# Graph attention layer on one core: the low half of the attention output is made before VectorE's wait for the scores, and the last row scale of a step is split in two around it

## The chip, the cores and the metric

One Trainium2 chip, one of its cores. The metric is the device time of one execution in microseconds. A core has TensorE (PE; its weight loads are shown apart, as PEld), VectorE (DVE), ScalarE (ACT), GpSimd (POOL) and SyncE (SP, which issues the DMAs here). Each engine works through its own instructions in order, and they meet through semaphores alone.

## The reference, cut to what matters

64 graphs of 128 nodes, hidden size 384, 12 heads of 32, all in float32:

```python
q = (x @ Wq.T).reshape(B, N, 12, 32); k = ...; v = (x @ Wv.T + bv)...
a = einsum('bnhd,bmhd->bhnm', q, k) * 384**-0.5 + adj[:, None]
a = where(all(a == 0, axis=-1)[..., None], -inf, a)
a = nan_to_num(softmax(a, axis=-1))
o = einsum('bhnm,bmhd->bnhd', a, v).reshape(B, N, 384)
out = layernorm(x + o @ Wo.T + bo)          # eps 1e-5
```

A row whose logits are all zero gives zero probabilities. That is why a row's scale is the inverse of its sum of exponentials only where the largest absolute logit is above zero.

## The kernel before

**Tiling.** Four graphs make a group, so there are 16 groups. The 12 heads are three chunks of four. A group is worked in three steps s = 0, 1, 2, one for each chunk; I call them the first, second and third step of a group. A *unit* u is one graph and one chunk (four heads), twelve to a group: units 4s to 4s+3 belong to step s. Groups 2 to 14 run in a hardware loop (`Fori`) on every engine; groups 0, 1 and 15 are written out on their own.

**Precision.** A product that has to be close to float32 is made of three passes over a rounded high half and the low half that is left: `xT_hi`, `xT_lo`, `w_hi`, `w_lo`, `oT_hi`, `oT_lo`. The attention output of a chunk, transposed, arrives in the PSUM bank `ps_oT`. ScalarE rounds it into `oT_hi` (`round_oT`, L333), and VectorE then subtracts to get `oT_lo` (`low_oT`, L438). Both are inputs of the output projection, much later.

**One step on each engine.** The order is written out by hand.

- TensorE: `values` (L690) of the chunk two steps back, `scores` of this step (L669), a first half of projections (in the first step `project_qk`, L633; in the second `project_v`, L643), a wait until *all* logits of this step are made, `transposes` of the step before (L678), and a second half of projections. The wait is there because the transposes write into the PSUM banks `ps_scores` out of which VectorE reads the scores.
- VectorE: waits for the scores (`logits_waits`, L408; in the first step for the negated adjacency as well), then in the first two steps `low_oT` of the chunk two steps back, then `minus_logits` of the step's four units (L415: 16 instructions, each with a read of its accumulator, `neg_max`). Each unit then gets `absolute_max` (L423) and `scale_of_rows`: a reciprocal of the sums (L429), which waits for ScalarE's exponentials, and one small `scalar_tensor_tensor` (L433), which makes `row_scale`. Copies of v, the residuals and the layer norm stand between them.
- ScalarE: `round_oT`, the exponentials of the four units (L310), and copies of q and k (L320) and of the transposed probabilities (L326). In the first step, `round_oT` stands ahead of everything else.
- GpSimd: multiplies each unit's probabilities by `row_scale` (`scale`, L258) as soon as that is there, and adds bo to the rows (L248). After the scale of a group's last unit, which stands at the end of the third step, it computes the layer norm's inverse deviation (L284).

VectorE's wait and `low_oT`, with which a step begins, and `scale_of_rows`, with which it ends, are these lines:

```python
if cur:
    logits_waits(g, s)
w = chunk_of(g, s - 2, prev, cur)
if w and s < 2:
    low_oT(*w)
...
if cur and (nxt or s == 0):
    scale_of_rows(g, GB * s + 3)
```

Of the kernel before, what the change touches and what calls it, by code (L numbers as in the profile page):

```python
# [14 lines left out]
GB = 4  # L15


def graph_attention(nc, x, xT, adj, wqT, wkT, wvT, woT, bv, bo, out):
# [6 lines left out]
    UNITS = NC * GB  # L25
# [3 lines left out]
    A_RING, E_RING, PT_RING = 4, 12, 4  # L29
# [4 lines left out]
    with ctx:  # L34
# [104 lines left out]
        def at(g, a_group, i):  # L139

            return g * a_group + (i + 1)

        def chunk_of(g, s, prev, cur):

            if s < 0:
                return (g - 1, s + STEPS) if prev else None
            return (g, s) if cur else None
# [4 lines left out]
        def oT_slot(g, c):  # L152

            return NC + c if c < 2 and known(g, GROUPS - 1) else c
# [217 lines left out]
        def _(dve):  # L372
# [34 lines left out]
            def logits_waits(g, s):  # L407
                dve.wait_ge(scores_done, at(g, STEPS, s))  # L408
                if s == 0:
                    dve.wait_ge(neg_adj_done, at(g, GB, GB - 1))  # L410
# [12 lines left out]
                nc.vector.tensor_reduce(abs_max[:, u % E_RING], neg_logits[:, u % A_RING], AX_X, ALU.max,  # L423
                                        apply_absolute_value=True).then_inc(abs_done, 1)

            def scale_of_rows(g, u):
                r = u % E_RING
                dve.wait_ge(exp_done, at(g, UNITS, u))
                nc.vector.reciprocal(inv_sum[:, r], exp_sum[:, r]).then_inc(inv_done, 1)  # L429
                dve.wait_ge(inv_done, at(g, UNITS, u))  # L430
                dve.wait_ge(abs_done, at(g, UNITS, u))

                nc.vector.scalar_tensor_tensor(out=row_scale[:, r], in0=abs_max[:, r], scalar=0.0,  # L433
                                               in1=inv_sum[:, r], op0=ALU.is_gt, op1=ALU.mult).then_inc(row_scale_done, 1)

            def low_oT(g, c):
                dve.wait_ge(oT_hi_done, at(g, STEPS, c))
                nc.vector.tensor_tensor(oT_lo[:, oT_slot(g, c)], ps_oT[:], oT_hi[:, oT_slot(g, c)].bitcast(F32), ALU.subtract) \  # L438
                    .then_inc(oT_lo_done, 1)
# [67 lines left out]
            def last_third_step(g):  # L507

                logits_waits(g, 2)
                for j in range(GB):  # L510
                    minus_logits(g, UNITS - GB + j)
                    if j == 0:
                        scale_of_rows(g, UNITS - GB - 1)
                for b in (0, 1):
                    residual(g - 1, b, ps_proj[OUT_BANK[b]])
                    absolute_max(g, UNITS - GB + b)
                    scale_of_rows(g, UNITS - GB + b)
                low_oT(g, 0)
                absolute_max(g, UNITS - 2)
                absolute_max(g, UNITS - 1)  # L520
                residual(g - 1, 2, ps_proj[OUT_BANK[2]])
                scale_of_rows(g, UNITS - 2)
                scale_of_rows(g, UNITS - 1)
                residual(g - 1, 3, ps_proj[OUT_BANK[3]])

            def end(g):

                low_oT(g, 1)
                for b in range(GB):
                    statistics(g - 1, b, y)  # L530
                for b in range(GB):
                    mean_and_variance(g - 1, b)
                var_plus_eps(g - 1, 0, GB, var_eps_done)
                low_oT(g, 2)
                dve.wait_ge(inv_std_done, at(g - 1, 1, 0))
                for b in range(GB):
                    normalise(b, y)
                last_layer_norms(g)

            def body(g, prev2, prev, cur, nxt):  # L540
                if prev and not cur:
                    end(g - 1)
                    return
                for s in range(STEPS):
                    if cur and not nxt and s == 2:
                        last_third_step(g)
                        continue
                    if cur:
                        logits_waits(g, s)
                    w = chunk_of(g, s - 2, prev, cur)  # L550
                    if w and s < 2:
                        low_oT(*w)
                    if prev and cur and s == 2:
                        residual(g - 1, 0, ps_proj[OUT_BANK[0]])
                    if cur:
                        for j in range(GB):
                            minus_logits(g, GB * s + j)
                    if cur and s == 1:
                        v_copy(g, 0, prev)
                        v_copy(g, 1, prev)  # L560
                    if prev and cur and s == 2:
                        residual(g - 1, 1, ps_proj[OUT_BANK[1]])
                        residual(g - 1, 2, ps_proj[OUT_BANK[2]])
                    if cur:
                        absolute_max(g, GB * s)
                        scale_of_rows(g, GB * s)
                    if cur and s == 1:
                        v_copy(g, 2, prev)
                    if prev and cur and s == 2:
                        residual(g - 1, 3, ps_proj[OUT_BANK[3]])  # L570
                    if cur:
                        absolute_max(g, GB * s + 1)
                        scale_of_rows(g, GB * s + 1)
                    if w and s == 2:
                        low_oT(*w)
                    if prev and cur and s == 2:
                        for b in range(GB):
                            statistics(g - 1, b, y)
                    if prev2 and s == 0:
                        dve.wait_ge(inv_std_done, at(g - 2, 1, 0))  # L580
                        for b in range(GB):
                            normalise(b, y)
                    if cur and not prev and s:
                        for j in range(GB):
                            first_probs_T(GB * (s - 1) + j)
                    if cur:
                        absolute_max(g, GB * s + 2)
                        absolute_max(g, GB * s + 3)
                    if prev and cur and s == 2:
                        for b in range(GB):  # L590
                            mean_and_variance(g - 1, b)
                        var_plus_eps(g - 1, 0, GB, var_eps_done)
                    if cur and s == 1:
                        v_copy(g, 3, prev)
                    if cur:
                        scale_of_rows(g, GB * s + 2)
                    if nxt and cur and s == 1:
                        for kc in range(NC):
                            round_xT(g + 1, kc)
                    if cur and (nxt or s == 0):  # L600
                        scale_of_rows(g, GB * s + 3)
            bodies(dve, body)

        @block.tensor
# [215 lines left out]
```

## Time and profile before

| | us |
|---|---|
| median of 3 runs | 628.87 (628.2 to 629.17) |
| the profiled execution | 629.19 |
| its span | 627.4 |
| PE busy | 608.1 (97%) |
| DVE busy | 566.1 (90%) |
| ACT busy | 469.5 (75%) |
| POOL busy | 373.8 (60%) |

The span runs from the first to the last recorded instruction of the profiled execution; 1.79 us of that execution lie around it. A busy share is an average over the whole span. The ends of matmuls are modelled, so for TensorE the *starts* of instructions are the surer numbers.

### The profile page before, as it was taken

The numbers are of one execution on the slowest core, as the hardware profiler recorded it, in microseconds if no ns is written. First come the engines' busy times: TensorE is split into PE (matmuls) and PEld (weight loads), VectorE is DVE, ScalarE is ACT, GpSimd is POOL, SyncE is SP. The second block draws the span as 40 slices with busy tenths as digits, with TensorE's granted clock in tenths as the row PEclk, the third lists the DMA queues.
The fourth block names the chain that finished last, engine by engine and source line by source line (L and its number), as shares of the span: only waits on it lengthen the run. The fifth ranks groups of instructions, "written<-read, shape, count | busy, mean of one in ns | idle before, by whom it ended". The sixth has DMA issues, their size and how long they took to land.

```text
span 627.4 us, 19014 instructions
## 1 busy us (share of the span) xinstructions
PE 608.1 (97%) x5856; PEld 531.1 (85%) x5856; DVE 566.1 (90%) x2562; ACT 469.5 (75%) x1869; POOL 373.8 (60%) x392
## 2 busy tenths in 40 slices
PE   6979999999999999999999999999999999999995
PEld 4867989889798897989889898897989889898894
DVE  5787998989989899898989989999898989989896
ACT  3947688777877878688777876878688777876891
POOL 3566474665837467474665837567474675837751
PEclk9979999999999999999999999999999999999998
DMA  8210031210313103031220313103031220312102
GB/s 283 79 50 19 3 118 53 101 67 0 117 50 117 50 14 135 18 117 50 98 70 0 117 50 117 50 9 135 23 117 50 92 75 0 117 50 102 52 2 100
DMA packets 30694, 44.97 MB, mean 72 GB/s; under 512 B 1232, under 2 KB 28368, under 8 KB 30672
## 3 DMA queue, kind: packets, MB, share of 16 engines
q1 hardware_dynamic: 30672, 44.70, 20.7%
q8 instruction: 11, 0.18, 0.1%
q14 instruction: 11, 0.09, 0.0%
HBM read 32.11 MB, written 12.58 MB: 71 GB/s over the span
## 4 chain that ended last, share of the span: by engine, by line
PE 91%; DVE 3%; ACT 1%; DMA 1%; SPq 1%; issue 1%; POOLq 0%; POOL 0%; DVEq 0%
PE ps_proj L633 30%; PE ps_proj L653 16%; PE ps_proj L643 15%; PE ps_scores L678 13%; PE ps_scores L669 8%; PE ps_oT L690 8%; DMA wo_raw<-in_woT 1%; DVE neg_logits L415 1%; ACT probs L310 1%; DVE probs_T L460 1%; DVE abs_max L423 0%; SPq L181 0%; DVE v L447 0%; SPq L192 0%; SPq L186 0%
## 5 line engine op out<-in xcount | busy, mean ns | idle before, releaser
L310 ACT ACTIVATE probs<-neg_logits,neg_max 128x128 f32<-128x128 f32 x768 | 300.4, 403 | 117.4 <-DVE neg_max L415 117.4
L258 POOL TENSOR_TENSOR probs<-probs,row_scale 128x512 f32<-128x512 f32 x192 | 205.4, 1070 | 228.9 <-DVE row_scale L433 223.1
L415 DVE CUSTOM_DVE_ANT_0 neg_logits<-ps_scores,neg_adj 128x128 f32<-128x128 f32 x768 | 165.6, 286 | 3.9 <-PE ps_scores L669 3.6
L310 ACT ACTIVATION_READ_ACCUMULATOR probs<-neg_logits,neg_max 128x1 f32 x768 | 153.5, 200 | 0.0
L423 DVE TENSOR_REDUCE abs_max<-neg_logits 128x4 f32<-128x512 f32 x192 | 126.0, 677 | 0.0
L326 ACT COPY probs_T<-ps_scores 128x512 f32<-128x512 f32 x184 | 94.2, 600 | 8.1 <-PE ps_scores L678 8.0
L678 PE MATMUL ps_scores<-ident,probs 128*128 128x128 f32 x768 | 92.5, 273 | 0.9
L678 PEld LDWEIGHTS ps_scores<-ident,probs 128*128 128x128 f32 x768 | 85.3, 141 | 8.8 <-issue 6.6
L433 DVE SCALAR_TENSOR_TENSOR row_scale<-abs_max,inv_sum 128x4 f32<-128x4 f32 x192 | 61.3, 319 | 6.6
L653 PE MATMUL ps_proj<-wo_hi,oT_hi 128*128 128x384 f32 x189 | 65.9, 349 | 0.0
L653 PE MATMUL ps_proj<-wo_hi,oT_lo 128*128 128x384 f32 x189 | 64.0, 338 | 0.0
L653 PE MATMUL ps_proj<-wo_lo,oT_hi 128*128 128x384 f32 x189 | 64.0, 338 | 0.0
L415 DVE DVE_READ_ACCUMULATOR2_ANT neg_max<- 128x1 f32 x768 | 63.9, 83 | 0.0
L248 POOL TENSOR_TENSOR x_rows<-x_rows,bo_rows 128x384 f32<-128x384 f32 x60 | 58.9, 1012 | 0.0
L669 PE MATMUL ps_scores<-k_sb,q_sb 32*128 32x128 f32 x1536 | 57.2, 286 | 0.7 <-ACT q_sb L320 0.7
L690 PE MATMUL ps_oT<-probs_T,v 128*32 128x128 f32 x1536 | 52.7, 279 | 4.8 <-DVE v L447 3.1
L669 PEld LDWEIGHTS ps_scores<-k_sb,q_sb 32*128 32x128 f32 x1536 | 48.0, 189 | 10.8 <-issue 9.7
L272 POOL TENSOR_TENSOR xT_lo<-xT_raw,xT_hi 128x512 fp32r<-128x512 f32 x45 | 57.1, 1297 | 0.0
L690 PEld LDWEIGHTS ps_oT<-probs_T,v 128*32 128x32 f32 x1536 | 39.7, 111 | 20.2 <-issue 18.0
L438 DVE TENSOR_TENSOR oT_lo<-ps_oT,oT_hi 128x512 fp32r<-128x512 f32 x48 | 33.0, 688 | 17.9 <-PE ps_scores L669 16.3
L429 DVE RECIPROCAL inv_sum<-exp_sum 128x4 f32<-128x4 f32 x192 | 32.6, 170 | 16.2 <-ACT probs L310 16.1
L643 PE MATMUL ps_proj<-wv_hi,xT_hi 128*128 128x384 f32 x192 | 46.8, 352 | 0.0
(70 smaller groups left out, 1050.1 us busy)
## 6 DMA issues: line engine op xcount, KB each, us to landing
xT_raw<-in_xT SPq DMA_DIRECT2D x15, 768.0 KB, 5.5
x_rows<-in_x SPq DMA_DIRECT2D x15, 768.0 KB, 4.5
out<-y SPq DMA_DIRECT2D x15, 768.0 KB, 3.6
adj_raw<-in_adj SPq DMA_DIRECT2D x16, 256.0 KB, 3.6
xT_raw<-in_xT SPq DMA_DIRECT2D x3, 256.0 KB, 4.0
x_last<-in_x SPq DMA_DIRECT2D x1, 768.0 KB, 6.0
out<-y_last SPq DMA_DIRECT2D x4, 192.0 KB, 2.0
wv_raw<-in_wvT SPq DMA_DIRECT2D x1, 576.0 KB, 7.0
```

Source lines behind the costliest of these rows:

```text
L258: nc.gpsimd.tensor_tensor(e, e, row_scale[:, u % E_RING].unsqueeze(2).to_broadcast([P, HC, N]), ALU.mult).then_inc(probs_scaled, 1)
L310: last = nc.scalar.activation(probs[:, r, h], neg_logits[:, u % A_RING, h], ACT.Exp, scale=-1.0, bias=neg_max[:, r, h:h + 1], accum_out=ex ...
L326: nc.scalar.copy(probs_T[:, u % PT_RING].rearrange("p h n -> p (h n)"), ps_scores[u % GB][:]) \
L415: last = nc.vector.tensor_tensor_reduce(out=neg_logits[:, u % A_RING, h], in0=ps_scores[h][:, b * N:(b + 1) * N], in1=neg_adj[:, b], scale ...
L423: nc.vector.tensor_reduce(abs_max[:, u % E_RING], neg_logits[:, u % A_RING], AX_X, ALU.max, apply_absolute_value=True).then_inc(abs_done, 1)
L433: nc.vector.scalar_tensor_tensor(out=row_scale[:, r], in0=abs_max[:, r], scalar=0.0, in1=inv_sum[:, r], op0=ALU.is_gt, op1=ALU.mult).then_ ...
L633: last = pe.matmul(ps_proj[QK_BANK[i]][:], parts[n][0][:, kc, cols], parts[n][1][:, kc], start=(n == 0 and kc == 0), stop=(n == 2 and kc = ...
L643: last = pe.matmul(ps_proj[V_BANK[b]][:, 0:HID], x_part[:, kc, nodes], w_part[:, kc], start=(n == 0 and kc == 0), stop=(n == 2 and kc == N ...
L653: last = pe.matmul(bank[:, 0:HID], o_part[:, oT_slot(g, kc), nodes], w_part[:, kc], start=(kc == 0 and n == 0), stop=(kc == NC - 1 and n = ...
L669: last = pe.matmul(ps_scores[h][:, nodes], q_sb[head, c, nodes], k_sb[head, c, nodes], start=True, stop=True)
L678: last = pe.transpose(ps_scores[b][:, h * N:(h + 1) * N], probs[:, u % E_RING, h], ident[:])
L690: last = pe.matmul(ps_oT[h * HD:(h + 1) * HD, b * N:(b + 1) * N], v[:, b, ch:ch + HD], probs_T[:, b, h], start=True, stop=True)
```

## The change

`scale_of_rows` is divided into `inverse_of_sums` (the wait for the exponentials and the reciprocal) and `masked_inverse` (the small `scalar_tensor_tensor` that gives `row_scale`). In the first and second step of a group, `low_oT` now stands ahead of `logits_waits`. For the last unit of the third step and of the first step, the reciprocal stays at the end of its step; its `masked_inverse` moves into the following step, behind `low_oT` and the wait for the scores and ahead of `minus_logits`. The last unit of the second step keeps both parts together. No instruction is added or taken out, and the other engines' programs are untouched.

```diff
-            def scale_of_rows(g, u):
+            def inverse_of_sums(g, u):
                 r = u % E_RING
                 dve.wait_ge(exp_done, at(g, UNITS, u))
                 nc.vector.reciprocal(inv_sum[:, r], exp_sum[:, r]).then_inc(inv_done, 1)
+
+            def masked_inverse(g, u):
+                r = u % E_RING
                 dve.wait_ge(inv_done, at(g, UNITS, u))
                 dve.wait_ge(abs_done, at(g, UNITS, u))
 
                 nc.vector.scalar_tensor_tensor(out=row_scale[:, r], in0=abs_max[:, r], scalar=0.0,
                                                in1=inv_sum[:, r], op0=ALU.is_gt, op1=ALU.mult).then_inc(row_scale_done, 1)
+
+            def scale_of_rows(g, u):
+                inverse_of_sums(g, u)
+                masked_inverse(g, u)
...
-                    if cur:
-                        logits_waits(g, s)
                     w = chunk_of(g, s - 2, prev, cur)
                     if w and s < 2:
                         low_oT(*w)
+                    if cur:
+                        logits_waits(g, s)
+                    if cur and s < 2 and (prev or s):
+                        masked_inverse(*((g, GB - 1) if s else (g - 1, UNITS - 1)))
...
-                    if cur and (nxt or s == 0):
+                    if cur and (s == 0 or s == 2):
+                        inverse_of_sums(g, GB * s + 3)
+                    if cur and nxt and s == 1:
                         scale_of_rows(g, GB * s + 3)
```

## Rows read from the trace of the kernel before

**Rows 1.** The page: span, busy time, the chain that ended last by engine.

```profile
span 627.4 us, 19014 instructions
...
PE 608.1 (97%) x5856; PEld 531.1 (85%) x5856; DVE 566.1 (90%) x2562; ACT 469.5 (75%) x1869; POOL 373.8 (60%) x392
...
PE 91%; DVE 3%; ACT 1%; DMA 1%; SPq 1%; issue 1%; POOLq 0%; POOL 0%; DVEq 0%
```

**Rows 2.** Waits, 64 to 554 us: engine, line, releaser: us in total, times, longest.

```profile
PEld ps_scores L678 <- issue: 6.6, 13, 0.5
```

**Rows 3.** Windows, TensorE, first steps: looped group, group 15, group 1: length, busy, granted clock.

```profile
313.24:325.98 12.74, 12.67 (x120) 1.00 0.19 69
577.00:589.46 12.46, 12.46 (x120) 1.00 0.18 64
49.55:62.21 12.66, 12.65 (x120) 1.00 0.07 20
```

**Rows 4.** Timeline, TensorE, a looped group's first step: start, duration, engine, line.

```profile
313.24 1.17 PE L669 MATMUL ps_scores<-k_sb,q_sb 32*128 32x128 f32 x32
...
317.95 0.86 PE L633 MATMUL ps_proj<-xT_lo,wq_hi 128*128 128x512 f32 x3
318.88 1.96 PE L678 MATMUL ps_scores<-ident,probs 128*128 128x128 f32 x16
...
318.88 1.73 PEld L678 LDWEIGHTS ps_scores<-ident,probs 128*128 128x128 f32 x16 [0.51 <-issue]
```

**Rows 5.** Timeline, VectorE, the same step.

```profile
313.21 0.17 DVE L429 RECIPROCAL inv_sum<-exp_sum 128x4 f32<-128x4 f32 x1
313.41 1.02 DVE L433 SCALAR_TENSOR_TENSOR row_scale<-abs_max,inv_sum 128x4 f32<-128x4 f32 x1
314.69 0.69 DVE L438 TENSOR_TENSOR oT_lo<-ps_oT,oT_hi 128x512 fp32r<-128x512 f32 x1 [0.26 <-PE ps_scores L669]
315.30 0.28 DVE L415 CUSTOM_DVE_ANT_0 neg_logits<-ps_scores,neg_adj 128x128 f32<-128x128 f32 x1
...
318.67 0.08 DVE L415 DVE_READ_ACCUMULATOR2_ANT neg_max<- 128x1 f32 x1
```

**Rows 6.** Timeline, ScalarE and GpSimd, the same step.

```profile
313.37 0.59 ACT L333 CAST oT_hi<-ps_oT 128x512 fp32r<-128x512 f32 x1 [0.42 <-PE ps_oT L690]
...
313.37 2.18 POOL L258 TENSOR_TENSOR probs<-probs,row_scale 128x512 f32<-128x512 f32 x2 [1.66 <-DVE row_scale L433]
```

**Rows 7.** One line's instructions: duration ns min/median/max, L433 and L438.

```profile
L433 DVE SCALAR_TENSOR_TENSOR row_scale<-abs_max,inv_sum x192: 161/164/1018, 18.7 to 610.2; 128x4 f32<-128x4 f32 x192
...
L438 DVE TENSOR_TENSOR oT_lo<-ps_oT,oT_hi x48: 678/691/693, 45.4 to 615.5; 128x512 fp32r<-128x512 f32 x48
```

**Rows 8.** Timeline, end of the run: VectorE's `low_oT` released by ScalarE.

```profile
614.90 0.59 ACT L333 CAST oT_hi<-ps_oT 128x512 fp32r<-128x512 f32 x1 [1.95 <-PE ps_oT L690]
...
615.52 0.69 DVE L438 TENSOR_TENSOR oT_lo<-ps_oT,oT_hi 128x512 fp32r<-128x512 f32 x1 [1.57 <-ACT oT_hi L333]
```

**Rows 9.** Timeline, group 15's first step: VectorE's `low_oT`, TensorE's transposes.

```profile
578.24 0.69 DVE L438 TENSOR_TENSOR oT_lo<-ps_oT,oT_hi 128x512 fp32r<-128x512 f32 x1
...
582.41 1.92 PE L678 MATMUL ps_scores<-ident,probs 128*128 128x128 f32 x16
```

**Rows 10.** Timeline, a looped group's second step: how it begins.

```profile
325.98 1.17 PE L669 MATMUL ps_scores<-k_sb,q_sb 32*128 32x128 f32 x32
...
325.94 0.18 DVE L429 RECIPROCAL inv_sum<-exp_sum 128x4 f32<-128x4 f32 x1 [0.60 <-ACT probs L310]
...
327.31 0.69 DVE L438 TENSOR_TENSOR oT_lo<-ps_oT,oT_hi 128x512 fp32r<-128x512 f32 x1 [0.84 <-PE ps_scores L669]
...
326.26 0.60 ACT L333 CAST oT_hi<-ps_oT 128x512 fp32r<-128x512 f32 x1
```

**Rows 11.** Timeline, one group earlier, second step: last logits, first transposes.

```profile
293.61 0.08 DVE L415 DVE_READ_ACCUMULATOR2_ANT neg_max<- 128x1 f32 x1
...
294.02 1.84 PEld L678 LDWEIGHTS ps_scores<-ident,probs 128*128 128x128 f32 x16
```

## The prediction

> **What bounds the kernel now.** I read the page first. TensorE is busy for 97% of the span and makes up 91% of the chain that ended last [rows 1], so an edit on VectorE can only win time in which TensorE waits for VectorE. The share of 90% for VectorE says nothing by itself. The next view is the list of waits over the looped groups: the reader should look for a wait that comes once per group. There is one at the transposes (L678): 13 gaps ahead of their first weight load, 6.6 us in total, 0.51 us each [rows 2]. It carries the label "issue", which names no releaser, so the timeline has to say whose it is.
>
> The third view is TensorE's timeline in a looped group's first step. The last three passes of project_qk start at 317.95 and passes of this kind follow each other every 0.70 us or so; the transposes would start at 318.65 and start at 318.88 [rows 4]. VectorE's last read of the maxima in this step begins at 318.67 and ends at 318.75 [rows 5], 0.13 us before. So this step ends with TensorE waiting for the logits.
>
> The fourth view prices it, by whole windows from one scores to the next. The first step takes 12.74 us in a looped group, 12.66 us in group 1, and 12.46 us in group 15, with the clock granted in full in all three [rows 3]. The three windows hold the same 120 recorded matmuls. In group 15 VectorE starts low_oT 1.24 us after the first scores matmul (578.24 less 577.00), in a looped group 1.45 us after it (314.69 less 313.24), and the transposes of group 15 start 5.41 us after the scores (582.41 less 577.00) against 5.64 us [rows 3, 4, 5, 9]. TensorE's gap follows VectorE's start. The wait is thus worth 12.74 - 12.46 = 0.28 us in each of the 13 looped groups, 12.66 - 12.46 = 0.20 us in group 1, and nothing in group 15.
>
> In the second step there is a reserve instead: the last read ends at 293.69 and the first weight load comes at 294.02, without a gap [rows 11], so 0.33 us less some 0.1 us for the semaphore are spare. The third step is not touched by the edit, except that its last row scale is parted.
>
> **The change in the first step of a group.** Today VectorE's order is: reciprocal of unit 11 (313.21), its scalar_tensor_tensor (313.41, 1.02 us long), low_oT at 314.69, first logits at 315.30 [rows 5]. Two things are lost there.
>
> First, the scalar_tensor_tensor takes 0.16 us at best (minimum 161, median 164 ns) and 1.02 us here [rows 5, 7]. It ends at 314.43. GpSimd's first scale of a pair of 2.18 us began at 313.37, so it ended near 314.4 [rows 6]: the small instruction stood until GpSimd was done. That is how this case shows the two engines excluding each other. low_oT is not subject to it: it ran at 314.69 inside GpSimd's second scale (to 315.55), in 0.69 us, and over all 48 of them it took 678 to 693 ns [rows 5, 6, 7].
>
> Second, low_oT itself is 0.61 us ahead of the first logits (315.30 - 314.69), though its input is old.
>
> After the edit, with TensorE's and ScalarE's start of the step as they are:
> - The reciprocal is done at 313.38. ScalarE finishes oT_hi at 313.37 + 0.59 = 313.96 [rows 5, 6]. At the end of the run low_oT starts 0.03 us after such a cast (615.52 against 615.49) [rows 8]. So low_oT starts at 314.0 and the next instruction can start 0.61 us later, at 314.6.
> - The loop's jump and its waits lie between the reciprocal and low_oT, in the 0.6 us during which VectorE waits for ScalarE anyhow. Today they come behind the late scalar_tensor_tensor, where 0.26 us pass before low_oT [rows 5].
> - The scores end at 314.41 (313.24 + 1.17), and in the second step VectorE answers 0.16 us behind that modelled end (327.31 against 327.15) [rows 4, 10]. So they are seen by 314.57, before low_oT is through. No waiting is left there.
> - The moved scalar_tensor_tensor starts at 314.6. GpSimd has ended its scale of unit 10 at 314.4 and has nothing to do but wait for this very row scale, so nothing holds it up. It holds the queue for about 0.1 us: bounds are 0 (if it fits under the waits) and its whole 0.16 us; I take 0.1.
> - First logits at 314.7 instead of 315.3: VectorE is 0.6 us earlier (0.5 to 0.7).
>
> To leave no stall, TensorE's weight load has to come earlier by between 0.28 us (the stall of the window) and 0.51 us (the whole gap ahead of the load) [rows 2, 3]; I take 0.4. The 0.6 us cover even the upper bound. So the whole stall goes, and what VectorE gains beyond it buys nothing, since TensorE is then at its own pace. That is the value of group 15, 12.46 us.
>
> **Second step.** Reciprocal of unit 3 at 325.94, low_oT at 327.31; oT_hi ends at 326.86, after the scores have begun at 325.98 [rows 10]. ScalarE is fed by the logits of the first step, so it moves forward with them. Even if it didn't, low_oT could start at 326.9 and be through at 327.5, and logits follow at 327.6 instead of 327.9: 0.3 us earlier. TensorE has no gap here, so this is worth nothing; it only adds to a reserve.
>
> **What is delayed.** GpSimd gets the row scales of units 11 and 3 later than now: unit 11's at 314.8 instead of 314.43, unit 3's at about 327.2 instead of 326.5. Behind unit 11 in its queue stand its scale, the inverse deviation, four additions of bo and the scales of the next units. The transposes of unit 11 come at the end of that step's set, those of unit 3 in the second step's set, by which time GpSimd has long been through (in the first step a set begins 5.64 us after its scores [rows 4]; one scale is half of 2.18 us [rows 6]). Delays of half a microsecond are small against these. No queue of SP and no DMA is passed. VectorE's chain at the end of the first step has 0.60 us of idle before the reciprocal of unit 3 [rows 10]; a less lucky meeting with GpSimd (up to 0.85 us, 1.018 less 0.164 [rows 7]) eats the 0.6 us won plus a part of that, and then still meets the second step's reserve.
>
> **The sum.** Looped groups: 13 x 0.28 = 3.64 us. Group 1: 0.20 us. Group 0 has no low_oT at these places, and its moved row scale stands where it stood, next to the same wait: 0 (0.1 us either way). Group 15: 0. The third steps: 0. Together 3.84 us. The profiled execution of 629.19 us would be 625.35 us, its span 623.6 us. It lies 0.32 us above the median of the runs, 628.87 us, so the forecast for the median is 628.87 - 3.84 = **625.0 us**, 0.6% faster.
>
> Both ends of the uncertain terms: if VectorE gained only half of what I take (0.3 us), the weight load would still be 0.1 us late in 14 groups, and 3.84 - 1.4 = 2.4 us would be won: 626.5 us. If the gap of 0.51 us before the weight load were the true price, 6.6 us in the loop would go [rows 2]: 622.2 us. I take the windows, since they hold the whole step and not one modelled gap.
>
> **Rivals.**
>
> A. *The wait only changes its releaser, or the gap isn't VectorE's.* For it: the trace labels the gap "issue"; TensorE works in a loop in these 13 groups and outside it in group 15. Against: group 1 isn't in the loop either and has a stall of 0.20 us, and the gap begins to close only as VectorE starts earlier. Time: 628.9 us.
>
> B. *The moved scalar_tensor_tensor meets GpSimd at its new place: slower.* It stands directly ahead of the logits now, where every delay is TensorE's. Place: 314.6. Price: if it has to wait for a whole GpSimd instruction, 1.02 us as in [rows 5], the first logits come at about 315.7 instead of 315.3, and the 0.4 us are added in 14 groups: 628.87 + 5.6 = 634.5 us. It decides from the point where GpSimd's scale of unit 10 ends later than 314.6, that is 0.2 us later than now. Against: that scale is started by unit 10's row scale, which the edit leaves alone, and behind it GpSimd has no work that it could begin.
>
> The Trainium skill, page "SBUF — State Buffer", section "Who interferes with whom", has the rule behind B: a VectorE instruction with two SBUF inputs and a GpSimd instruction that reads SBUF shut each other out for the whole of whichever starts first, while a VectorE instruction with at most one SBUF input is free of it. The trace agrees with both halves: 1.02 us for the row scale beside a GpSimd scale, 0.69 us for low_oT (one input in PSUM) beside the next one. By that rule alone every place next to a GpSimd instruction would be a risk; what it would cost here is rival B's 634.5 us.
>
> C. *More than the windows show is won:* the gap of 0.51 us before the load is all real. 622.2 us.
>
> **Chances.** Forecast, with its partial form: 0.76. A: 0.13. B: 0.08. C: 0.03. A measurement of this kernel can tell about 0.2% from no change, 1.26 us, so the line for "faster" is 627.6 us: forecast and C are faster (0.79), A is the same (0.13), B slower (0.08). The range goes from 623.8 us (a fifth more gained in each group and half a microsecond of scatter) to 628.4 us: it holds the forecast down to its weakest form and the lower part of A. Left out are B, C and the rest of A, 0.2.
>
> **What would show it.** In the trace after: the windows of the first step in looped groups at 12.46 to 12.5 us; the row of L678 with 13 gaps of "issue" gone; low_oT released by ScalarE's oT_hi in first steps, near 0.8 us after the scores' start; the first logits 1.5 us after the scores' start instead of 2.06; and the row scale of unit 11 at 0.16 us. The prediction is wrong if the logits are early and the gap stays (A), or if the moved row scale lasts about 1 us in many groups (B), or if a new gap on TensorE of some tenths appears in the second step.

## The result, and the profile after

The changed kernel takes 625.52 us (median of 6 runs, 625.23 to 626.17) against 628.9 us for the kernel before beside it. The ratio is 0.9943, with a 95% interval of 0.9931 to 0.9955: faster, by 3.4 us. On another occasion it was 625.53 us and 0.9940 (0.9927 to 0.9954). Forecast were 625.0 us, a range of 623.8 to 628.4 us, and "faster" with 0.79.

The page of the changed kernel; columns as in [rows 1]. Lines from 433 of the old file on have moved by 3 to 11: L436 is the row scale, L445 low_oT, L680 the scores, L689 the transposes, L701 the values.

```profile
span 623.9 us, 19025 instructions
...
PE 605.3 (97%) x5856; PEld 532.4 (85%) x5856; DVE 561.4 (90%) x2562; ACT 469.7 (75%) x1869; POOL 372.3 (60%) x392
```

The waits from 64 to 551 us, which stand against [rows 2]:

```profile
DVE oT_lo L445 <- ACT oT_hi L333: 18.9, 26, 1.0
ACT probs_T L326 <- PE ps_scores L689: 13.0, 13, 1.0
```

The 13 gaps ahead of the transposes' first weight load are gone. low_oT is released by ScalarE 26 times, where the scores released it before. ScalarE now waits 1.0 us for the transposes in each group instead of 0.5, which costs nothing: the windows below show that TensorE doesn't wait for it.

The windows of the first step, scores to scores, looped group, group 15 and group 1, against [rows 3]:

```profile
311.78:324.25 12.47, 12.47 (x121) 1.00 0.18 63
573.58:586.04 12.46, 12.46 (x120) 1.00 0.15 53
49.98:62.45 12.47, 12.47 (x121) 1.00 0.07 20
```

All three now take what group 15's took before, so I call 12.46 to 12.47 us TensorE's own pace: 0.27 us less in the looped group, 0.19 us less in group 1, nothing less in group 15. VectorE's and TensorE's timelines in that step, against [rows 4, 5], and GpSimd's, against [rows 6]:

```profile
311.75 0.17 DVE L429 RECIPROCAL inv_sum<-exp_sum 128x4 f32<-128x4 f32 x1
312.54 0.69 DVE L445 TENSOR_TENSOR oT_lo<-ps_oT,oT_hi 128x512 fp32r<-128x512 f32 x1 [0.62 <-ACT oT_hi L333]
313.28 0.16 DVE L436 SCALAR_TENSOR_TENSOR row_scale<-abs_max,inv_sum 128x4 f32<-128x4 f32 x1
313.36 0.29 DVE L415 CUSTOM_DVE_ANT_0 neg_logits<-ps_scores,neg_adj 128x128 f32<-128x128 f32 x1
...
311.78 1.17 PE L680 MATMUL ps_scores<-k_sb,q_sb 32*128 32x128 f32 x32
...
317.19 1.91 PE L689 MATMUL ps_scores<-ident,probs 128*128 128x128 f32 x16
...
311.91 1.04 POOL L258 TENSOR_TENSOR probs<-probs,row_scale 128x512 f32<-128x512 f32 x1 [1.67 <-DVE row_scale L436]
313.53 1.04 POOL L258 TENSOR_TENSOR probs<-probs,row_scale 128x512 f32<-128x512 f32 x1 [0.57 <-DVE row_scale L436]
```

low_oT begins 0.76 us after the scores' start, as forecast. The row scale lasts 0.16 us. The first logits come at 1.58 us instead of 2.06, so 0.48 us earlier, where 0.6 (0.5 to 0.7) was forecast: after low_oT, whose follower could start at 313.15, the scores still had to be waited for until 313.28. The transposes start 5.41 us after the scores instead of 5.64.

**Where the 3.5 us of span come from.** From group 1's scores to group 15's it was 577.00 - 49.55 = 527.45 us and is 573.58 - 49.98 = 523.60 us: 3.85 us less, against 3.84 in the forecast's sum. The second trace of the changed kernel and those of experiments 3, 4, 5, 7 and 9 have 523.6 us here as well. What lies behind group 15's scores is 0.08 us shorter (50.32 for 50.40). But group 1's scores begin 0.43 us later, and that takes the rest. 0.26 us of this are there at group 0's second step, before any edited instruction has run. That part is scatter: over the 13 traces of this document group 0's second step begins anywhere from 23.17 to 24.55 us, and two traces of one and the same kernel (experiment 3) have 23.30 and 24.55. The other part is in the next stretch (values of group 0's third step, before and after):

```profile
23.45 1.17 PE L669 MATMUL ps_scores<-k_sb,q_sb 32*128 32x128 f32 x32
...
35.98 1.94 PE L690 MATMUL ps_oT<-probs_T,v 128*32 128x128 f32 x32 [3.14 <-DVE v L447]
```

```profile
23.71 1.17 PE L680 MATMUL ps_scores<-k_sb,q_sb 32*128 32x128 f32 x32
...
36.42 1.93 PE L701 MATMUL ps_oT<-probs_T,v 128*32 128x128 f32 x32 [3.31 <-DVE v L454]
```

12.53 us before, 12.71 us after: TensorE waits for VectorE here, and VectorE is 0.18 us later.

### The profile page after: what moved, and what is told of

It reads as the page before. It is cut to its first block, busy times and chain, and to the rows that moved or that the text cites. A ratio compares the mean times of both kernels' runs of the same rounds, so it can differ in the third digit from the quotient of the medians.

```text
span 623.9 us, 19025 instructions
## 1 busy us (share of the span) xinstructions
PE 605.3 (97%) x5856; PEld 532.4 (85%) x5856; DVE 561.4 (90%) x2562; ACT 469.7 (75%) x1869; POOL 372.3 (60%) x392
## 4 chain that ended last, share of the span: by engine, by line
PE 91%; DVE 3%; ACT 1%; DMA 1%; SPq 1%; issue 1%; POOLq 0%; POOL 0%; DVEq 0%
PE ps_proj L644 30%; PE ps_proj L664 16%; PE ps_proj L654 16%; PE ps_scores L689 13%; PE ps_scores L680 8%; PE ps_oT L701 8%; DMA wo_raw<-in_woT 1%; DVE neg_logits L415 1%; ACT probs L310 1%; DVE probs_T L467 1%; DVE abs_max L423 0%; SPq L181 0%; DVE v L454 0%; SPq L192 0%; SPq L186 0%
## 5 line engine op out<-in xcount | busy, mean ns | idle before, releaser
L689 PE MATMUL ps_scores<-ident,probs 128*128 128x128 f32 x768 | 91.6, 272 | 0.0
L689 PEld LDWEIGHTS ps_scores<-ident,probs 128*128 128x128 f32 x768 | 86.6, 141 | 3.5 <-DVE neg_max L415 0.2
L680 PE MATMUL ps_scores<-k_sb,q_sb 32*128 32x128 f32 x1536 | 57.2, 286 | 0.7 <-ACT q_sb L320 0.7
L701 PE MATMUL ps_oT<-probs_T,v 128*32 128x128 f32 x1536 | 52.7, 279 | 4.9 <-DVE v L454 3.3
L680 PEld LDWEIGHTS ps_scores<-k_sb,q_sb 32*128 32x128 f32 x1536 | 48.0, 189 | 10.8 <-issue 9.7
L701 PEld LDWEIGHTS ps_oT<-probs_T,v 128*32 128x32 f32 x1536 | 39.7, 111 | 20.4 <-issue 18.2
L445 DVE TENSOR_TENSOR oT_lo<-ps_oT,oT_hi 128x512 fp32r<-128x512 f32 x48 | 33.0, 688 | 23.1 <-ACT oT_hi L333 23.1
L436 DVE SCALAR_TENSOR_TENSOR row_scale<-abs_max,inv_sum 128x4 f32<-128x4 f32 x192 | 45.4, 236 | 6.3
L496 DVE TENSOR_SCALAR y<-y,mean_var,inv_std 128x384 f32<-128x384 f32 x60 | 46.0, 826 | 0.0
```

Source lines behind the costliest of these rows:

```text
L680: last = pe.matmul(ps_scores[h][:, nodes], q_sb[head, c, nodes], k_sb[head, c, nodes], start=True, stop=True)
L689: last = pe.transpose(ps_scores[b][:, h * N:(h + 1) * N], probs[:, u % E_RING, h], ident[:])
L701: last = pe.matmul(ps_oT[h * HD:(h + 1) * HD, b * N:(b + 1) * N], v[:, b, ch:ch + HD], probs_T[:, b, h], start=True, stop=True)
```

## Experiments

In all of them t is the time since the start of the scores in a looped group's first step, and the window is that step's, to the next scores. Each kernel ran against the kernel before on its chip.

**1. low_oT ahead, row scales whole.** From the kernel before:

```diff
-                    if cur:
-                        logits_waits(g, s)
                     w = chunk_of(g, s - 2, prev, cur)
                     if w and s < 2:
                         low_oT(*w)
+                    if cur:
+                        logits_waits(g, s)
+                    if w and s < 2:
+                        nc.vector.reciprocal(spare[:], halves[:]).then_inc(spare_done, 1)
```

`halves` is a small tile of constants, and nothing reads `spare` or waits for `spare_done`.

> The changed kernel with the parting undone: low_oT stands ahead of the waits for the scores in the first and second step, each row scale is again made whole at the end of its step. A reciprocal of four constants (about 0.1 us of queue, like the moved row scale) carries the wait behind low_oT. Theory (both halves are needed: low_oT can only use the wait for the scores if nothing that GpSimd can hold up, and no jump of the loop, stands ahead of it): unit 11's row scale still lasts about 1 us, low_oT starts near 1.45 us after the first scores matmul of a looped first step as in the kernel before, logits near 2.15 us, the window of that step stays at 12.74 us or grows to 12.85; 628.9 to 630.3 us. Rival (moving low_oT is what wins, the parting is an ornament): window at 12.47 us, 625.3 us.

Measured: 625.28 us, ratio 0.9941 (0.9927 to 0.9955). My theory was wrong and the rival right. VectorE's timeline (scores from 311.24) and the window:

```profile
311.46 1.02 DVE L437 SCALAR_TENSOR_TENSOR row_scale<-abs_max,inv_sum 128x4 f32<-128x4 f32 x1
312.40 0.68 DVE L442 TENSOR_TENSOR oT_lo<-ps_oT,oT_hi 128x512 fp32r<-128x512 f32 x1
313.00 0.16 DVE L558 RECIPROCAL spare<-halves 128x4 f32<-128x4 f32 x1
313.08 0.25 DVE L419 CUSTOM_DVE_ANT_0 neg_logits<-ps_scores,neg_adj 128x128 f32<-128x128 f32 x1
```

```profile
311.24:323.74 12.50, 12.50 (x120) 1.00 0.22 76
```

The row scale is held up for its 1.02 us as before and is through at t = 1.24. low_oT follows without a gap (its row begins at t = 1.16; two such rows overlap by some 0.08 us), without the 0.26 us that I had given to the loop's jump. The logits come at t = 1.84, and that is early enough for TensorE but for 0.03 us.

**2. Row scales parted, low_oT behind the waits.** From the changed kernel:

```diff
-                    if w and s < 2:
-                        low_oT(*w)
                     if cur:
                         logits_waits(g, s)
+                    if w and s < 2:
+                        low_oT(*w)
```

> The changed kernel with low_oT put back behind the waits for the scores; row scales parted as in the change. Theory: the scores are seen about 1.3 us after their first matmul, low_oT takes 0.61 us of queue and the moved row scale 0.1 us, so the logits start at 2.0 to 2.06 us after the scores, as in the kernel before (2.06): window of the looped first step 12.70 to 12.74 us, 628.2 to 629.0 us. Rival (the 1 us of the blocked row scale was the loss, low_oT's place is an ornament): logits at 1.5 us, 625.5 us.

Measured: 630.58 us, ratio 1.0022 (1.0012 to 1.0032): not the same as before but slower. Scores from 313.54:

```profile
314.99 0.69 DVE L445 TENSOR_TENSOR oT_lo<-ps_oT,oT_hi 128x512 fp32r<-128x512 f32 x1 [1.32 <-PE ps_scores L680]
315.60 0.15 DVE L436 SCALAR_TENSOR_TENSOR row_scale<-abs_max,inv_sum 128x4 f32<-128x4 f32 x1
315.67 0.28 DVE L415 CUSTOM_DVE_ANT_0 neg_logits<-ps_scores,neg_adj 128x128 f32<-128x128 f32 x1
```

```profile
313.54:326.35 12.81, 12.67 (x120) 1.00 0.15 54
```

low_oT starts at t = 1.45 with an idle engine ahead of it, exactly where it started before with a held-up row scale ahead of it. So in the loop the held-up row scale had cost nothing: it lay wholly in the wait for the scores. Taken out of there and put behind it, it costs its 0.07 us, 13 times in the loop (0.9 us), and group 0's 0.18 us.

Group 15 of the kernel before had said so already: its row scale is held up for 1.02 us too, and its window is the short one, 12.46 us.

```profile
577.17 1.02 DVE L433 SCALAR_TENSOR_TENSOR row_scale<-abs_max,inv_sum 128x4 f32<-128x4 f32 x1
```

Group 1 is the exception. There the row scale starts 0.35 us later against the scores (t = 0.52) and ends at t = 1.54, and it, not the scores, released low_oT. Group 1 before, and in this experiment:

```profile
51.01 0.68 DVE L438 TENSOR_TENSOR oT_lo<-ps_oT,oT_hi 128x512 fp32r<-128x512 f32 x1
```

```profile
50.81 0.69 DVE L445 TENSOR_TENSOR oT_lo<-ps_oT,oT_hi 128x512 fp32r<-128x512 f32 x1 [0.75 <-PE ps_scores L680]
```

That is t = 1.46 before and 1.24 with the row scale out of the way (scores from 49.57), and the window of group 1 falls from 12.66 to 12.53 us although the row scale's 0.07 us now stand ahead of the logits.

**3. Group 0's row scale whole.** From the changed kernel:

```diff
-                    if cur and s < 2 and (prev or s):
+                    if prev and cur and s < 2:
                         masked_inverse(*((g, GB - 1) if s else (g - 1, UNITS - 1)))
...
-                    if cur and (s == 0 or s == 2):
+                    if cur and ((s == 0 and prev) or s == 2):
                         inverse_of_sums(g, GB * s + 3)
-                    if cur and nxt and s == 1:
+                    if cur and ((nxt and s == 1) or (s == 0 and not prev)):
                         scale_of_rows(g, GB * s + 3)
```

> The changed kernel, but in group 0 the row scale of the first step's last unit is whole and at the end of its step, as before the change; all else as changed. Theory: in group 0, where TensorE waits for VectorE at the values, the moved row scale costs about 0.2 us (first logits of the second step 1.91 us after the scores instead of 1.72), so the values of group 0's third step come 0.2 us earlier against its second step's scores: 625.3 us, 0.2 us below the changed kernel. Rival (the 0.2 us are scatter of the start): no difference in that distance.

> The kernel with the parting left out in group 0 only, beside the changed one on the same chip: 0.2 us below it if the 0.19 us found in group 0's third step reach the end, less than the comparison can tell; the distance from the scores of group 0's second step to the values of its third is 12.51 to 12.53 us against 12.71.

> The changed kernel once more, on the same chip and against the same runs of before as the others: 0.9945 of the time before, 625.4 us; the window of the looped first step 12.47 us; first scores of group 0's second step to its values in the third 12.71 us.

Measured: 624.74 us, ratio 0.9936 (0.9921 to 0.9951); the second time 625.94 us, 0.9944 (0.9930 to 0.9958), beside 625.53 us and 0.9940 for the changed kernel. As total times the two can't be told apart. The trace can:

```profile
23.30 1.17 PE L680 MATMUL ps_scores<-k_sb,q_sb 32*128 32x128 f32 x32
...
35.81 1.08 PE L701 MATMUL ps_oT<-probs_T,v 128*32 128x128 f32 x32 [3.12 <-DVE v L454]
```

12.51 us. The distance is 12.51 to 12.53 us in every trace with the whole row scale there (before, 3 twice, 1, 6 and 9) and 12.70 to 12.72 us in every one with the parted one (the changed kernel twice, 2, 4, 5, 7 and 8). So the parting costs 0.18 us in group 0. It isn't only the instruction's own time; VectorE's rows in the kernel before and in the changed one:

```profile
24.79 0.16 DVE L433 SCALAR_TENSOR_TENSOR row_scale<-abs_max,inv_sum 128x4 f32<-128x4 f32 x1
25.17 0.29 DVE L415 CUSTOM_DVE_ANT_0 neg_logits<-ps_scores,neg_adj 128x128 f32<-128x128 f32 x1 [0.22 <-issue]
```

```profile
25.11 0.17 DVE L436 SCALAR_TENSOR_TENSOR row_scale<-abs_max,inv_sum 128x4 f32<-128x4 f32 x1
25.62 0.29 DVE L415 CUSTOM_DVE_ANT_0 neg_logits<-ps_scores,neg_adj 128x128 f32<-128x128 f32 x1 [0.35 <-issue]
```

From row scale to logits it is 0.38 us there and 0.51 us here, with idle time marked "issue", where in the loop it is 0.08 us. What that idle time is stays open.

**4. low_oT behind the logits.** From the changed kernel:

```diff
-                    if w and s < 2:
-                        low_oT(*w)
...
                             minus_logits(g, GB * s + j)
+                    if w and s < 2:
+                        low_oT(*w)
```

> The changed kernel, but low_oT stands behind minus_logits in the first and second step instead of ahead of the waits. Theory (only the time of the logits counts, not what VectorE does in its wait): logits at 1.35 to 1.45 us after the scores, window of the looped first step 12.46 us, 625.2 to 625.8 us, the same as the changed kernel. Rival (VectorE's time is short elsewhere, so that 0.6 us put back behind the logits come out somewhere): above 626.5 us, with a gap on TensorE in the second step.

Measured: 625.65 us, ratio 0.9945 (0.9932 to 0.9959); window and logits (scores from 310.42):

```profile
310.42:322.88 12.46, 12.46 (x120) 1.00 0.17 59
```

```profile
311.94 0.17 DVE L436 SCALAR_TENSOR_TENSOR row_scale<-abs_max,inv_sum 128x4 f32<-128x4 f32 x1 [1.38 <-PE ps_scores L680]
312.02 0.29 DVE L415 CUSTOM_DVE_ANT_0 neg_logits<-ps_scores,neg_adj 128x128 f32<-128x128 f32 x1
```

The window is the expected one and the theory holds, though the logits come at t = 1.60 and not at 1.35 to 1.45. low_oT need not be hidden in the wait; it must only be out of the way of the logits. VectorE has 0.6 us for it later on: the second step's window stays at 11.92 us.

**5. The power ahead of the last scale.** On GpSimd, from the changed kernel:

```diff
+                        if prev and cur and s == 2 and j == 3:
+                            pool.wait_ge(var_eps_done, at(g - 1, 1, 0))
+                            nc.gpsimd.tensor_tensor(inv_std[:], var_eps[:], neg_half[:], ALU.pow)...
                         if cur:
                             scale(g, GB * s + j)
...
-                        if prev and cur and s == 2 and j == 3:
-                            pool.wait_ge(var_eps_done, at(g - 1, 1, 0))
-                            nc.gpsimd.tensor_tensor(inv_std[:], var_eps[:], neg_half[:], ALU.pow)...
```

> The changed kernel, but on GpSimd the power that gives the layer norm's inverse deviation (1.02 us, it reads SBUF) stands ahead of the scale of a group's last unit instead of behind it, so that GpSimd is at work when VectorE issues the moved row scale of unit 11. Theory (rival B's mechanism is real and only GpSimd's idleness keeps it away): the power runs from about 1.2 to 2.2 us after the scores' start, the row scale issued at 1.50 us lasts until then (about 0.7 us instead of 0.16), first logits at 2.25 us; the runs so far put the window of a looped first step at 12.47 us up to logits at 1.8 us and one for one above that (2.06: 12.74; 2.13: 12.81), so it becomes 12.9 us in 14 groups: 631.8 us (630.5 to 633). Rival (the two engines don't exclude each other; the long row scales had another cause): row scale 0.16 us, window 12.47 us, 625.5 us.

Measured: 631.82 us, ratio 1.0042 (1.0028 to 1.0056), the very time that I expected, and for another reason. Only the rows show that. VectorE and GpSimd in the loop (scores from 311.07), and TensorE and its granted clock in the last group:

```profile
312.57 0.16 DVE L436 SCALAR_TENSOR_TENSOR row_scale<-abs_max,inv_sum 128x4 f32<-128x4 f32 x1
...
312.20 1.02 POOL L277 TENSOR_TENSOR inv_std<-var_eps,neg_half 128x4 f32<-128x4 f32 x1
...
612.01 0.65 PE L689 MATMUL ps_scores<-ident,probs 128*128 128x128 f32 x4 [4.38 <-POOL probs L258]
```

```profile
614.00:616.00 2.00, 2.00 (x24) 0.50 0.00 0
```

The row scale ran inside the power's span and wasn't held up; the window stayed at 12.47 us. The same holds in all 14 groups. The time was lost once, in the last group, where the variance comes only after the whole third step: the power, and the last scale behind it, waited for that, and TensorE waited 4.4 us for the last scale. After this wait TensorE's granted clock was 0.50 for some 3 us, which took time as well. From group 15's first scores to the end it took 56.4 us instead of 50.3. That the sum came out right is luck: my edit had made a new wait that I had not looked for.

**6. The kernel before, scores waited for last.**

```diff
             def logits_waits(g, s):
-                dve.wait_ge(scores_done, at(g, STEPS, s))
                 if s == 0:
                     dve.wait_ge(neg_adj_done, at(g, GB, GB - 1))
+                dve.wait_ge(scores_done, at(g, STEPS, s))
...
+                    w = chunk_of(g, s - 2, prev, cur)
+                    if w and s < 2:
+                        dve.wait_ge(oT_hi_done, at(w[0], STEPS, w[1]))
                     if cur:
                         logits_waits(g, s)
-                    w = chunk_of(g, s - 2, prev, cur)
                     if w and s < 2:
-                        low_oT(*w)
+                        low_oT(*w, wait=False)
```

> The kernel before the change, with the same instructions in the same order; only VectorE's waits at the start of a step are turned round: oT_hi and (first step) the negated adjacency first, both long there, the scores last. Theory (the 0.26 us between the end of the blocked row scale and low_oT in a looped first step are the answer to the scores and to the waits that stand behind that one, each some 0.06 to 0.1 us, and not the loop's jump): low_oT starts at 1.33 us instead of 1.45 us after the scores, logits at 1.94 us, window 12.62 us: 1.6 us less, 627.3 us. Rival (the loop's jump or the release of the scores itself is all of it): low_oT stays at 1.45 us, 628.9 us.

Measured: 626.72 us, ratio 0.9956 (0.9943 to 0.9970). No instruction moved or went. Scores from 311.80:

```profile
311.98 1.01 DVE L433 SCALAR_TENSOR_TENSOR row_scale<-abs_max,inv_sum 128x4 f32<-128x4 f32 x1
313.05 0.69 DVE L439 TENSOR_TENSOR oT_lo<-ps_oT,oT_hi 128x512 fp32r<-128x512 f32 x1
313.65 0.28 DVE L415 CUSTOM_DVE_ANT_0 neg_logits<-ps_scores,neg_adj 128x128 f32<-128x128 f32 x1
```

```profile
311.80:324.33 12.53, 12.53 (x120) 1.00 0.21 74
```

low_oT starts at t = 1.25, 0.20 us earlier than before and 0.06 us behind the end of the held-up row scale. Two waits that had long been satisfied, standing *behind* the one that releases last, had cost those 0.20 us. I expected 0.12. In the looped second step, where one such wait stood behind, low_oT starts 0.09 us earlier (t = 1.24 instead of 1.33).

This holds in the hardware loop only. In the groups that are written out low_oT started at t = 1.24 with the old order, and with the new one it starts later. Group 15's first step (scores from 574.07), against 578.24 less 577.00 in the kernel before:

```profile
575.41 0.69 DVE L439 TENSOR_TENSOR oT_lo<-ps_oT,oT_hi 128x512 fp32r<-128x512 f32 x1 [0.15 <-PE ps_scores L672]
```

That is t = 1.34, and the window there grows from 12.46 to 12.56 us. In the second steps of groups 1 and 15 it is 1.31 instead of 1.24, and the first logits of group 0's first step come at 1.36 instead of 1.24, in experiment 9 too. Why the two kinds of group differ stays open.

**7 and 8. A memset (7) or a streaming addition (8) on GpSimd.** From the changed kernel, one or the other; the diff shows the addition:

```diff
+                        if prev and cur and nxt and s == 2 and j == 3:
+                            nc.gpsimd.tensor_tensor(blank[:, 0:HID], bo_rows[:], bo_rows[:], ALU.add)...
+                            # in 7 instead: nc.gpsimd.memset(blank[:], 0.0)...
                         if cur:
                             scale(g, GB * s + j)
```

> The changed kernel with one more instruction on GpSimd in groups 1 to 14: an addition over 384 floats per partition from SBUF to SBUF (about 0.98 us, like those of bo), ahead of the scale of the group's last unit, where the power stood before. It tells whether it is a stream of reads that shuts VectorE's moved row scale out, which the power over four elements did not. Theory: the addition runs from 1.2 to 2.15 us after the scores' start, the row scale issued at 1.50 us lasts 0.65 us, first logits at 2.2 us, window of the looped first step 12.47 + (2.2 - 1.8) = 12.87 us, 14 times: 631.1 us (630 to 632.5). Rival (GpSimd's scales held the row scale up in another way, for instance through the row scale's own buffer): row scale 0.16 us, window 12.47 us, 625.5 us.

> As the kernel with the addition, but the added GpSimd instruction is a memset of 1152 floats per partition, which only writes SBUF (about 1.2 us by the length of the memsets at the start). Theory (what shuts the row scale out is GpSimd's reading): row scale 0.16 us, logits at 1.58 us, window 12.47 us, 625.5 us. Rival (any long GpSimd instruction does): logits at 2.3 us or later, window 12.95 us or more, above 631 us.

The addition (8): 627.26 us, ratio 0.9962 (0.9949 to 0.9975). Scores from 312.75:

```profile
314.25 0.47 DVE L440 SCALAR_TENSOR_TENSOR row_scale<-abs_max,inv_sum 128x4 f32<-128x4 f32 x1
314.64 0.28 DVE L419 CUSTOM_DVE_ANT_0 neg_logits<-ps_scores,neg_adj 128x128 f32<-128x128 f32 x1
...
313.88 0.83 POOL L278 TENSOR_TENSOR blank<-bo_rows 128x384 f32<-128x384 f32 x1
```

```profile
312.75:325.32 12.57, 12.57 (x120) 1.00 0.16 57
```

Here the row scale is held up until 314.72, and the addition ends at 314.71. It was shorter than I took it to be (0.83 us), so the loss is smaller than the 630 to 632.5 us expected, but the direction is rival B's.

The memset (7): 626.15 us, ratio 0.9949 (0.9936 to 0.9962), window 12.47 us. Its span covers the row scale, which isn't held up (scores from 311.33):

```profile
312.84 0.16 DVE L440 SCALAR_TENSOR_TENSOR row_scale<-abs_max,inv_sum 128x4 f32<-128x4 f32 x1
...
312.44 1.06 POOL L278 MEMSET blank<- 128x1152 f32 x1
```

**9. All that the runs point to:** group 0 as in experiment 3, and in every step the wait for the scores last.

```diff
+                    moved = cur and ((s == 0 and prev) or (s == 1 and prev))
+                    if moved:
+                        m = (g, GB - 1) if s else (g - 1, UNITS - 1)
+                        dve.wait_ge(inv_done, at(m[0], UNITS, m[1]))
+                        dve.wait_ge(abs_done, at(m[0], UNITS, m[1]))
                     if cur:
                         logits_waits(g, s)
-                    if cur and s < 2 and (prev or s):
-                        masked_inverse(*((g, GB - 1) if s else (g - 1, UNITS - 1)))
+                    if moved:
+                        masked_inverse(*m, wait=False)
```

In `logits_waits` the scores stand last, as in experiment 6.

> The changed kernel with what the runs point to: group 0's row scale not parted (0.19 us less in group 0), and every wait at a step's start ahead of the one for the scores. Theory: logits of a looped first step at 1.45 us instead of 1.58 us, but TensorE is at its own pace from 1.8 us on, so the window stays at 12.46 us: 625.3 us, the same as the changed kernel within what can be told. Rival (there is still something to win in earlier logits): window below 12.45 us, 624 us or less.

Measured: 625.43 us, ratio 0.9937 (0.9924 to 0.9950). It beats the kernel before and can't be told from the changed one. Scores from 311.63:

```profile
313.06 0.28 DVE L415 CUSTOM_DVE_ANT_0 neg_logits<-ps_scores,neg_adj 128x128 f32<-128x128 f32 x1
```

```profile
311.63:324.09 12.46, 12.46 (x120) 1.00 0.19 66
```

**The runs in one table**, for the looped first step, by the first logits:

| kernel | first logits, t | window | first logits + 10.68 |
|---|---|---|---|
| 9 | 1.43 | 12.46 | |
| changed, 3, 5, 7 | 1.58 | 12.47 | |
| 4 | 1.60 | 12.46 | |
| 1 | 1.84 | 12.50 | 12.52 |
| 6 | 1.85 | 12.53 | 12.53 |
| 8 | 1.89 | 12.57 | 12.57 |
| before | 2.06 | 12.74 | 12.74 |
| 2 | 2.13 | 12.81 | 12.81 |

Up to about 1.8 us the window is TensorE's; beyond, a hundredth on VectorE is a hundredth on TensorE, to within 0.02 us. In the groups that are written out the same holds with 10.61 instead of 10.68: 1.85 and 12.46 us in group 15 before, 1.92 and 12.53 in groups 1 and 15 of experiment 2.

## Why the prediction was right, and where it wasn't

- *What bounds the kernel.* Right. The wait marked "issue" was TensorE's wait for the logits (table). Rival A is refuted: TensorE's program is the same in all these kernels, and its gap follows VectorE.
- *The price of 0.28, 0.20 and 0 us per group and the sum of 3.84 us.* Right: 3.85 us between group 1's and group 15's scores. "TensorE's gap follows VectorE's start" is only part of it, though: low_oT's 0.21 us between a looped group and group 15 make 0.21 of the 0.28 us, and the other 0.07 us are the difference of 10.68 and 10.61 above, on the way from the logits to the transposes. Both go once TensorE no longer waits. Taking the stall from whole windows against an undisturbed one, and not from the gap of 0.51 us ahead of the load, made the difference; rival C is out. VectorE had to be earlier by 0.28 us, the lower end of the 0.28 to 0.51 us that were given.
- *"Two things are lost there. First, the scalar_tensor_tensor ..."* Wrong in the loop, so for 3.64 of the 3.84 us. The hold-up is real, but it cost nothing there (experiments 1 and 2): low_oT at t = 1.45 was released by the scores, with or without it. Only in group 1 was it what released low_oT, and its 0.20 us are the hold-up's. I had subtracted end from start on one engine and not asked what else would have released the next instruction at that moment. The second loss, low_oT's own 0.61 us ahead of the logits, was the whole of it in the loop, and 0.22 of the 0.61 us were enough but for 0.03 us of window (experiment 1). So the change won by one of its two halves, and the parting mattered in group 1 alone, where low_oT still starts at t = 1.46 in experiment 1. That the total came out right all the same is luck as far as the first loss goes: the second alone was larger than what TensorE needed.
- *The loop's jump behind the late row scale.* Wrong. low_oT followed the row scale without a gap when the scores' wait was moved away (1), and after 0.06 us when it stood last (6). The 0.26 us were the answer to the scores and the waits behind that one, of which the order alone makes up 0.20 us. My answer of 0.16 us was read off the second step, where one wait stands behind the scores' and none for the adjacency. In the changed first step three stand there, the adjacency's and the two of the moved row scale: it starts at t = 1.50, and at 1.36, right behind low_oT, with the three ahead (9). Hence 1.46 us forecast for the logits and 1.58 found. The margin covered it.
- *The moved row scale: 0 to 0.16 us, taken as 0.1.* Right in size: 0.07 to 0.08 us of queue. In the loop it lies below the knee at 1.8 us and is free.
- *Group 0: "0 (0.1 us either way)".* Mis-sized: 0.18 us lost. Here VectorE's time is TensorE's.
- *Unit 3's row scale at about 327.2.* Misread: by the prediction's own second step low_oT is through at 327.5, and the row scale stands behind it. It was done 1.51 us after the scores (1.36 + 0.15), which is 327.49 in that count. It cost nothing.
- *Rival B.* It did not occur. Its mechanism exists (8), and GpSimd is idle at that place, as I had argued. Its price of one whole GpSimd instruction was an upper end: what remains of a running instruction counts, 0.31 us beyond the row scale's own 0.16 us in 8. Further back, where nothing waits for them, row scales of the changed kernel are still held up (one for 0.94 us at 317.55, inside an addition of bo). By the Trainium skill, "SBUF — State Buffer", section "Who interferes with whom", a VectorE instruction with two SBUF inputs contends with a GpSimd instruction that reads SBUF and not with one that only writes it. The addition and the memset agree with that. Of an instruction with at most one SBUF input the Trainium skill says there that it doesn't contend outside the 2-port perf modes; the prediction told this without that condition. The Trainium skill, same page, section "SBUF: two separate sides", says of such a pair that whichever starts first holds the shared ports "for the whole instruction". The power does not fit these words: it reads SBUF, its span is 1.02 us, and a row scale issued into it lasted 0.16 us in all 14 groups (0.37 us into it in 12 of them, 0.24 and 0.71 us in the other two). The measurement decides, as far as GpSimd's spans can be trusted, which this profile gives roughly; whether some other part of the power's span holds a row scale up was not tried.
- *The total.* The medians differ by 3.4 us, and the ratio's interval allows 2.8 to 4.3 us: it holds both the sum of 3.84 and that sum less group 0's 0.18 us. The 0.26 us of later start in the trace are scatter, as said above, and not the change's.

## What to carry to other kernels

Ahead of a wait on which the busiest engine depends, put what isn't urgent, and let nothing that another engine doesn't need at once stand behind it; before giving an earlier instruction the blame, ask what else would have released the next one at that moment. An instruction that looks expensive (1 us instead of 0.16) is free while it lies in a wait, and taking it out of there can make the kernel slower. Where several waits stand together, try the one that is released last as the last in the program: that alone gave 2.5 us here, by the groups in the hardware loop, while it cost some 0.1 us at such a place in a group that was written out.

## What the runs showed of the hardware that I had not expected

- Order of waits: two waits already satisfied, behind the one released last, cost 0.20 us in a looped group (experiment 6: low_oT at t = 1.25 instead of 1.45). In the groups that are written out the old order was the better one, by 0.07 to 0.12 us (t = 1.24 instead of 1.34 in group 15).
- TensorE's clock near the start. During a wait of 3.1 us in group 0 it was lowered to half (1.2 GHz) in the kernel before and stayed there from 34.8 to 41.6 us, and in the changed one from 35.4 to 42.2 us. In experiment 1 it was still granted in full after the same wait and was lowered only at 48.1 us, 1.0 us behind a wait of 2.2 us, and for 3.4 us. Windows of the kernel before, then of experiment 1:

```profile
34.80:41.60 6.80, 5.62 (x68) 0.50 0.01 2
```

```profile
36.00:38.00 2.00, 2.00 (x65) 1.00 0.04 8
49.00:51.00 2.00, 2.00 (x26) 0.50 0.11 29
```

The place of the drop moves between executions with nothing changed in TensorE's program. It isn't part of the gain, since the comparison from group 1 to group 15 lies behind it in both kernels. But in experiments 1 and 8 it falls into group 1's first step, which takes 14.02 and 13.57 us there; their looped windows lie behind it.
